# Band 0's nine steps set between the tap steps of the second offset round

**Profiler page.** One profiled execution on the slowest core, in us unless ns is written; L12 is line 12 of the kernel. 1 busy time (PEld: TensorE's weight loads), 2 busy tenths in 40 slices (PEclk: granted clock), 3 DMA queues, 4 the chain that ended last, 5 costly groups with the idle time before them and its releaser, 6 DMA issues.

```text
span 549.5 us, 7188 instructions; the slowest of 8 cores (545.1 to 549.5 us)
## 1 busy us (share of the span) xinstructions
PE 478.4 (87%) x2324; PEld 289.8 (53%) x2324; DVE 325.3 (59%) x750; ACT 355.3 (65%) x833; POOL 114.7 (21%) x137
## 2 busy tenths in 40 slices
PE   0399989999767998789999989999998999999980
PEld 0343335455433454566666666654676666776660
DVE  3502376888985567777665886552556555556314
ACT  1255543334213234899998997675899999999723
POOL 1000004575512156442220322010100121000000
PEclk9999999999966999799999999999999999999996
DMA  8767625222000121111101110421111111221303
GB/s 185 206 152 163 155 54 119 55 66 75 13 0 3 37 77 43 50 44 39 46 26 46 45 45 27 133 64 34 50 53 48 45 46 46 55 58 42 146 0 123
DMA packets 17204, 37.27 MB, mean 68 GB/s; under 512 B 5889, under 2 KB 7957, under 8 KB 17032
## 3 DMA queue, kind: packets, MB, share of 16 engines
q1 hardware_dynamic: 17160, 36.74, 25.1%
HBM read 17.66 MB, written 6.65 MB: 44 GB/s over the span
## 4 chain that ended last, share of the span: by engine, by line
PE 46%; ACT 18%; issue 16%; DVE 10%; SPq 5%; DMA 2%; POOL 1%; ACTq 0%; POOLq 0%; DVEq 0%
PE pair L1759 8%; PE pair L1770 7%; ACT pair L1111 6%; PE pair L1742 6%; SPq L809 5%; PE pair L1803 5%; PE pair L1676 4%; PE pair L1713 4%; PE pair L1714 3%; ACT S L1115 3%; ACT sampled L1089 3%; PE pair L1786 2%; DVE xp L1355 1%; DVE S L1485 1%; ACT S L1121 1%
## 5 line engine op out<-in xcount | busy, mean ns | idle before, releaser
L1111 ACT ACTIVATE pair<-pair 121x560 f32<-121x560 f32 (+1 forms) x180 | 125.9, 700 | 21.1 <-PE pair L1803 20.6
L1485 DVE SCALAR_TENSOR_TENSOR S<-pair,S 121x280 f32<-121x280 f32 (+1 forms) x180 | 86.8, 482 | 88.6 <-ACT S L1115 76.1
L1759 PE MATMUL pair<-S,gT 121*128 121x225 f32 (+3 forms) x416 | 133.4, 405 | 2.2 <-DVE S L1495 0.9
L1770 PE MATMUL pair<-sampled,def_w 128*128 128x280 f32 (+2 forms) x378 | 123.6, 415 | 0.7 <-ACT sampled L1089 0.7
L1089 ACT ACTIVATE sampled<-pair 128x225 f32<-128x225 f32 (+2 forms) x208 | 85.6, 414 | 14.2 <-PE pair L1759 13.5
L1355 DVE SCALAR_TENSOR_TENSOR xp<-pair,gw,vp 128x448 f32<-128x448 f32 x119 | 78.0, 679 | 25.3 <-PE pair L1714 24.8
L1115 ACT ACTIVATE S<-pair 121x280 f32<-121x280 f32 (+1 forms) x180 | 80.5, 447 | 0.1
L1759 PEld LDWEIGHTS pair<-S,gT 121*128 121x128 f32 x416 | 68.6, 192 | 18.6 <-ACT sampled L1089 6.6
L1770 PEld LDWEIGHTS pair<-sampled,def_w 128*128 128x128 f32 x378 | 68.8, 189 | 16.4 <-ACT sampled L1089 5.0
L929 POOL TENSOR_TENSOR y_im<-y_im,xp 128x448 f32<-128x448 f32 x40 | 42.7, 1068 | 63.5 <-DVE xp L1361 58.8
L1803 PE MATMUL pair<-R,sel 101*121 101x280 bf16 (+1 forms) x180 | 42.5, 318 | 10.8 <-DVE S L1485 9.7
(11 more groups left out here) (165 smaller groups left out, 566.5 us busy)
## 6 DMA issues: line engine op xcount, KB each, us to landing
gT<-pixels SPq DMA_DIRECT2D x220, 55.0 KB
stage<-xp SPq DMA_DIRECT2D x48, 130.2 KB, 2.5
stage<-xp SPq DMA_DIRECT2D x72, 72.2 KB, 2.1
x<-in_x SPq DMA_DIRECT2D x2, 896.0 KB, 7.6
pixels<-sampled SPq DMA_DIRECT2D x10, 168.0 KB
out<-d_im SPq DMA_DIRECT2D x1, 1568.0 KB, 5.5
x<-in_x SPq DMA_DIRECT2D x2, 672.0 KB, 9.2
out<-vp SPq DMA_DIRECT2D x3, 448.0 KB, 3.5
```

The costliest lines, as they stand in the source:

```text
L1111: nc.scalar.activation(both, both, ACT.Abs).then_inc(ax_ready.sem, 1)
L1485: nc.vector.scalar_tensor_tensor(to, bank[2 * (q % 2) + 1][0:SRC, 0:columns(q // TAPS)], -1.0, to, ALU.add, ALU.mult).then_inc(p_ready.sem, 1)
L1759: mm(bank[BANKS["sample", i, k][0][0]][:, 0:nt * SIZE[b] * SIZE[j]], gT_of[i % 2][:, j, :], s_of(i)[:, t0:t0 + nt, :, START[j]:START[j] + ...
L1770: last = mm(bank[BANKS["conv", i, p][0][0]][:, 0:n], def_w[:, t, :], samples_of(i)[:, t, at:at + n], start=t == 0, stop=t == TAPS - 1)
```

**Timings so far.**

| what | us |
|---|---|
| kernel before, median of 3 runs | 551.46 |
| lowest of 3 | 550.14 |
| the profiled execution's own time | 551.3 |
| its span, slowest core (core 4) | 549.5 |
| span of the other cores | 545.1 to 548.1 |
| TensorE busy | 478.4 (87%) |
| ScalarE busy | 355.3 (65%) |
| VectorE busy | 325.3 (59%) |
| GpSimd busy | 114.7 (21%) |

**Task.**

```python
x = x + _L0_conv_ref(_gn(x), ...)   # y = relu(bn(sum over 9 taps of patches(v) * w)); y*a0 + k*a1
x = x + _L1_conv_ref(_gn(x), ...)   # deformable 3x3 convolution, group norm, relu

# the second block
offset = conv3x3(x, offset_w) + offset_b            # 18 channels: (dy, dx) for each of 9 taps
samp   = bilinear samples of x at (py, px), 4 corners, 0 outside the image
out    = einsum('bkhwc,ock->bohw', samp, weight)
out    = relu(group_norm(out) * gn_gamma + gn_beta)
```

**Modification.** Of the 18 offset tap steps `u` of image 0, the last six (`u` from 12) each get one or two of band 0's nine steps behind them. The split of round 1's offsets stands behind all nine. Image 1's taps beside the offset rounds grow from three chunks to four (36 taps) and are spread over every step from `u` = 3 rather than every second one; none is left beside band 0. The ten pixel groups start at `u` = 0, not 3. The sync queue moves chunk 1's offsets, the only ones that band 0 reads, before those of chunks 0, 2 and 3. Two checks of the offsets' reach (`off_reach`) and image 0's last mean and scale stand some steps later.

```diff
+FIRST_STEP = 12
...
-    for c in range(EARLY):
+    for c in range(EARLY + 1):
         early += tap(1, c, *range(TAPS))
         early += [("y_relu", 1, c - 1)] if c else []
-    steps = len(OFF_ROUNDS) * TAPS
-    for u in range(steps):
-        i, t = divmod(u, TAPS)
-        out += [("off", 0, i, t)]
-        if u < BESIDE_OFF:
-            out += [("rows", 1, u), ("weights", 1, u), ("w_low", 1, u)]
-        elif u % 2:
-            beside_off = (steps - BESIDE_OFF + 1) // 2
-            v = (u - BESIDE_OFF) // 2
-            out += early[v * len(early) // beside_off:(v + 1) * len(early) // beside_off]
-        if BESIDE_OFF <= u < BESIDE_OFF + PIX_GROUPS:
-            out += [("pixels", 0, u - BESIDE_OFF)]
-        if t == TAPS - 1:
-            out += [("off_split", 0, i)]
...
-    for i in range(len(OFF_ROUNDS)):
-        at(0, 1 + 2 * i, ("off_reach", 0, i))
-    for c in range(EARLY, CHUNKS):
+    at(0, 4, ("off_reach", 0, 0))
+    at(1, 1, ("off_reach", 0, 1))
+    for c in range(EARLY + 1, CHUNKS):
...
-    at(TILES + 2, 4, ("d_mean", 0))
-    at(TILES + 2, 5, ("d_scale", 0))
+    at(TILES + 2, 6, ("d_mean", 0))
+    at(TILES + 2, 8, ("d_scale", 0))
...
-    for g in range(BANDS + 1):
+    def step(g, t):
+        return [("step", g, t), *beside.get((g, t), [])]
+
+
+    steps = len(OFF_ROUNDS) * TAPS
+    for u in range(steps):
+        i, t = divmod(u, TAPS)
+        out += [("off", 0, i, t)]
+        if u < PIX_GROUPS:
+            out += [("pixels", 0, u)]
+        if u < BESIDE_OFF:
+            out += [("rows", 1, u), ("weights", 1, u), ("w_low", 1, u)]
+        else:
+            beside_off = steps - BESIDE_OFF
+            v = u - BESIDE_OFF
+            out += early[v * len(early) // beside_off:(v + 1) * len(early) // beside_off]
+        if u >= FIRST_STEP:
+            for k in range((u - FIRST_STEP) * TAPS // (steps - FIRST_STEP), (u - FIRST_STEP + 1) * TAPS // (steps - FIRST_STEP)):
+                out += step(0, k)
+        if t == TAPS - 1:
+            out += [("off_split", 0, i)]
+    out += step(0, TAPS)
+    for g in range(1, BANDS + 1):
         for t in range(TAPS + 1):
-            out += [("step", g, t), *beside.get((g, t), [])]
+            out += step(g, t)
...
-            move_offsets(0, 0, parts_of[0], R_of[0])
+            move_offsets(0, 0, parts_of[0], R_of[0], (1,))
+            move_offsets(0, 0, parts_of[0], R_of[0], (0, 2, 3))
             load_sources(0)
             move_offsets(0, 1, parts_of[0], R_of[0])
```

**After the run.** Run time went up by 1.2%.

The changed kernel takes 557.12 us (median of 4 runs, 556.07 to 559.33) against 550.98 us (now of 4 runs as well), a ratio of 1.0122 with a 95% interval of 1.0078 to 1.0165. The forecast was 547.5 us within 543.5 to 551.5. The change makes the kernel 1.2% slower.

A forecast was written before the change was run, and what follows sets the result against it. TensorE was taken to bound the merged stretch: at best 5.4 us off, less 1 to 2 for waits, perhaps 1 back from the clock, part lost to the sync queue. Gain 3 to 5 us: 547.5 us, between 543.5 and 551.5.

The forecast's parts named there:

- At best 5.4 us, less 1 to 2 us for new waits: Offset taps merged with band 0: TensorE needs 28.5 us in place of 33.9, less 1 to 2 us for in-order waits.
- VectorE and ScalarE run under the offset taps: Their band 0 work overlaps the offset taps, where VectorE has 5.7 us and ScalarE 12.2 us free.
- The clock: TensorE's clock stood at 0.85 and 0.82 in the two stretches; a fuller TensorE may give back 1 us.
- The sync queue: In-order issue takes part back: band 1's sources land hardly earlier, near 240 us, against a first use near 245.2.
- The other side: Offset round: steps hold TensorE by in-order waits, late split brings band 1's sources 5 us late: 556 us; no separate chance.
- The gain stays: The 3 to 5 us gained by band 2 stays, since the bands behind are full on ScalarE or TensorE.

The follow-up runs named there:

- all three mended: Changed kernel with band 0's steps ahead of the taps, band 1's sources ahead of round two's moves, image 0's last mean and scale back: 551.66 us.
- the two issues swapped: Changed kernel with the sync queue issuing band 1's sources before round two's moves: 555.22 us, 1.0075 of the kernel before.
- the eight kernels: The kernel before (550.98 us), the changed kernel (557.12 us) and all the follow-up kernels made from the changed one, 549.48 to 556.77 us.

**Why the prediction was wrong.**

**The main cause.** The change slowed the kernel, 557.12 us against 550.98, because in the merged stretch TensorE and VectorE waited for each other in turn instead of overlapping. On the slowest core TensorE works 15.4, VectorE 14.9 and ScalarE 14.7 of the 23.95 us between the last taps ahead of band 0's first hats and band 0's first sample. With nothing changed but the order inside each merged tap step (band steps ahead of the taps) the kernel took 553.3 us, 3.8 of the 6.1 us less (by the mean span of a core over the runs, 2.8 of 5.4). Two further losses add to it, a late feed of the sync queue and a shifted mean; with all three mended the kernel took 551.66 us, ratio 1.0008.

**"At best 5.4 us, less 1 to 2 us for new waits."** The prediction added up TensorE's work of the two stretches and took off 1 to 2 us for waits in order. This is the step that failed. The busy sum was right: TensorE's work from the first offset matmul to band 0's first sample is 49.2 us in both kernels (the slowest core of each; for the means of the cores see the clock, below). The price of the waits was not. TensorE's idle time there went from 4.7 us to 9.4 (means of the cores), where I had it fall to 1 to 2. The hats of step q+1 need the pair of banks of step q-1, which its product on VectorE is the last to read. In a tap step with two band steps, that product stands on VectorE behind the tap products of the same tap step, and their matmuls TensorE has only just made. So TensorE's waits for hat products (from 205 to 252 us, means of the cores), 5.35 us in the kernel before, stayed at 5.45, and its waits for tap products and for ScalarE's cut, late behind the split, rose from 0.9 to 4.7 us. The busy shares, 9.95 of 15.40 us and so on, say how much would fit; they don't say that two in-order engines can fit it. With the steps first, TensorE's waits for hat products fell from 5.45 to 2.21 us and band 0's first sample came 3.1 us earlier. That TensorE's matmuls wait their turn agrees with the Trainium skill's page "TensorE: Matmul & The Clock Gate", section "Step-by-step: what each phase is for": only weight loads are pulled ahead, "The MATMULs themselves stay in program order". The trace agrees: the next offset tap, which needs nothing from the hats, stands behind hats that wait 1.6 us and doesn't go ahead of them.

**"VectorE and ScalarE run under the offset taps."** The idea was that band work would fill engines that were free. The change also put nine more taps into rounds in which TensorE had no idle time. With the interleaving alone undone these rounds lasted 42.5 us against 36.6, 5.5 us of it in the ten taps more that stood ahead of their last matmul, while band 0 shortened by only 0.6 us, to 14.6, since ScalarE's chain and not the taps paced it. I counted the taps as neutral because the total didn't change. They had been nearly free in band 0 and weren't in the rounds. So the kernel with the steps behind both rounds took 556.77 us, no better than the changed one: its first sample came 4.5 us later after the first offset matmul than in the kernel before, and interleaving in the order of the change took off only 1.8 of that.

**The clock.** I expected a fuller TensorE to give back 1 us. Ahead of band 0's first sample it did: the same 266 matmuls from the first offset matmul on kept TensorE busy 47.8 us in place of 49.7 (means of the cores), at a granted clock of 0.93 in place of 0.89. Behind it 1.4 of these 1.9 us were lost again. After TensorE's 2.5 us wait for ScalarE's cut the granted clock up to the first hats of band 2 was 0.80 in place of 0.94, and the 46 matmuls there took 11.8 us in place of 10.4. So the 2.8 us by which band 0's first sample came late are 4.7 us more of waits less 1.9 us of clock.

**The sync queue.** That it would take something back was right, and so was the mechanism; its size was off. I put the arrival of band 1's sources near 240 us, hardly earlier than before. They were only issued from 240.04 us and landed at 250.1, since the split of round two came at 233.36 and not near 223: the round itself ended 14 us later within the merged stretch, and the split stood behind nine band steps. TensorE waited 1.56 us for them on average. With the two issues swapped this wait was gone on every core and the kernel took 555.22 us. The Trainium skill's "DMA: Bandwidth & Descriptors", section "Issuing engines are not separate DMA queues", calls the time to initiate a DMA "usually small relative to the DMA itself". In this case's trace the last of these transfers took 0.72 us to issue and 2.40 us from the start of its issue to its landing, so the issue is no small part, and nine moves put 6.64 us of issue ahead of transfers that were already needed; the measured numbers decide.

**The other side.** My strongest case against the forecast named both halves: steps that hold TensorE by their waits on VectorE, and sources 5 us late, for 556 us. The first half was the main cause, and I gave it no price of its own; the second cost a wait of 1.56 us and not 5. That 556 lies 1.1 us from the measured time is luck in part.

**The part left out.** The prediction gave no price to image 0's last mean and scale, which stand two and three steps later in band 12. They cost 1.2 us: the hats of band 12 to 14 took 30.0 us and, with both stages back in place, 28.8, as before.

**"The gain stays."** Behind band 3 that step held, for the loss: from the hats of band 3 to those of band 12 each of the eight kernels takes 148.6 us. Ahead of band 3 it didn't. With the three losses mended and round two's split moved behind the last cut as well, band 0's first sample came 2.2 us earlier than in the kernel before, and the first hats of band 3 only 0.5 us.

**What to carry to other kernels.**

Before two stages are interleaved on in-order engines, write down one turn of the new order and follow each buffer's release through it: if an engine's release stands behind work that the other engine makes in the same turn, idle shares don't add up to overlap. Here it paid to put the stage with the longer round trip first in the turn, and the filler behind it (553.3 us against 557.1). Work that stands in a stretch where its engine is idle is nearly free; moving it to where the engine is full has its full price even if the total is unchanged. And when a producer moves later, look at everything that stands behind its transfers in the same issue queue.

**What the runs showed of the hardware.**

- A transfer of 18 rows of offsets holds the sync queue for 0.74 us (9 in 6.64 us) and one of sources for 0.76 us (11 in 8.40), in the kernel before and the changed one alike. Where nothing else limited, this issue time set the pace: with band 1's sources put ahead, 22 source transfers took 16.84 us.
- In the changed kernel the last of band 1's source transfers landed 2.4 us after its issue had begun (247.72 to 250.12 us).
- TensorE's granted clock fell to 0.59 in a 14.65 us stretch where it was busy 7.14 us in short pieces (band 0 without taps beside it), after standing at 1.00 through 20.95 us without a pause. Band 0 still took no longer there than in the kernel before (14.6 us against 15.2), as ScalarE paced it.
